# Routed experts: a replacing expert's weights in eight transfers, two under way, instead of two transfers

## The chip, the cores and the metric

The kernel runs on one core of one Trainium2 chip, in one launch. The metric is the device time of an execution in microseconds; the runs of a kernel are given by their median.

## What is computed

The reference is a small transformer of four layers on 8 x 512 = 4096 tokens of width 256, all in float32: attention, feed-forward, attention with a relative bias, feed-forward again. The change is in the feed-forward layer, which runs twice with the same weights. Cut to what matters:

```python
def _L0_ffn_ref(x, Wg, Ws1, Ws3, Ws2, We1, We3, We2):      # 8 routed experts, top 2 of them
    xf = x.reshape(-1, d)                                    # 4096 x 256
    gates = jax.nn.sigmoid(xf @ Wg)
    vals, idx = jax.lax.top_k(gates, 2)
    vals = vals / vals.sum(axis=-1, keepdims=True)
    w = jnp.zeros((T, E)).at[jnp.arange(T)[:, None], idx].add(vals)
    shared = jax.nn.silu(xf @ Ws1) * (xf @ Ws3) @ Ws2
    h = silu(einsum('td,edf->tef', xf, We1)) * einsum('td,edf->tef', xf, We3)   # f = 512
    routed = einsum('tef,efd,te->td', h, We2, w)
    return (shared + routed) / 3
```

The kernel computes for each token the two chosen experts only.

## The kernel before

`build_network` (L2441) runs four stages after one another: `build_attention_a`, `build_ffn` ("f1_"), `build_attention_b`, `build_ffn` ("f2_"). Every matrix product is done in two parts of lower precision, a high and a low one, so an expert's weights stand in DRAM already split: `up_d` holds for each expert 256 rows of 2 parts x 1024 numbers (gate and up side by side, 8 KB a row), `down_d` 512 rows of 2 parts x 256 numbers (2 KB a row). That is 2 MB and 1 MB, 3 MB per expert.

In `build_ffn` the shared expert comes first, together with the routing. The routing sorts the 8192 pairs of token and expert by expert into tiles of 128 rows, 71 tiles at most, each of one expert. The routed part then goes over the tiles in that order:

- GpSimd gathers the 128 token rows of a tile with an indirect DMA (`get_rows`, L1791 to L1802), four tiles ahead into a ring of four buffers.
- TensorE transposes them (`transpose_x`, L2350, its instructions at L2355), multiplies by the expert's gate and up weights (`front`, L2364), transposes the product and multiplies by the down weights (`down`, L2386), two tiles behind.
- ScalarE and VectorE move and split what lies between; VectorE weighs the result (`weigh_y`, L2203).
- GpSimd adds the 128 result rows to the output in DRAM with an accumulating indirect DMA (`add_y`, L1804 to L1814). Before it issues one it waits for the landing of the add before it (L1811), since two tiles can hold the same token.

GpSimd does these in program order: `get_rows` of tile s + 4, then `add_y` of tile s. In `get_rows` it waits among others for TensorE to have read the buffer that it fills.

The weights of four experts fit into the ring in SBUF (`ring`, `SLOTS` = 4). Experts 0 to 3 are loaded during the shared part, one by SP and three by ScalarE, with `load_expert` (L1612): two DMAs, the up matrices (L1614) and the down matrix (L1617), both signalling `w_loaded` of the slot. Experts 4 to 7 replace them. SP does that at the end of its program (L1688 to L1691), for each e in turn: `replace_expert(e)` reads the number of the last tile of expert e - 4, waits until TensorE has finished that tile, and calls `load_expert`; `signal_expert(e)` waits for both DMAs and adds one to `experts_ready`, which TensorE waits for before it uses expert e (L2397). Nothing else stands on SP in that stretch. SP's DMAs, ScalarE's and GpSimd's go through queues of their own (q1, q10 and q0 in the trace) to the same 16 DMA engines.

The lines that set when GpSimd may add:

```python
                wait(pool, y_ready, TILES + s + 1)
                wait_apart(pool, added, 16 * s)
                pool.indirect_dma_start(out=x_out[:, :], in_=y_t[:, r, :], in_offset=None, compute_op=ALU.add,
```

Of the kernel before, what the change touches and what calls it, by code (L numbers as in the profile page):

```python
# [4 lines left out]
F32 = mybir.dt.float32  # L5
# [5 lines left out]
P = 128  # L11
D = 256
KD = D // P
# [7 lines left out]
def wait(eng, sem, value):  # L21

    if not isinstance(value, int) or value > 0:
        eng.wait_ge(sem, value)


def wait_apart(eng, sem, value):

    wait(eng, sem, value)
    if not isinstance(value, int):  # L30
        eng.nop(nofuse=True)
# [1357 lines left out]
FF = 512  # L1389
KF = FF // P  # L1390
# [11 lines left out]
SLOTS = 4  # L1402
# [22 lines left out]
def build_ffn(nc, tag, x_in, Wg, Ws1, Ws3, Ws2, up_d, down_d, x_out, rows_d):  # L1425
# [4 lines left out]
    with ExitStack() as ctx:  # L1430
        def sb(name, shape, dt=F32):
            return ctx.enter_context(nc.sbuf_tensor(tag + name, shape, dt))

        def sem(name):
            return ctx.enter_context(nc.semaphore(tag + name))
# [6 lines left out]
        ring = sb("ring", [P, SLOTS, SLOT_W], F32R)  # L1442
# [70 lines left out]
        def s_raw(f):  # L1513

            return late[:, f % 2 * 3 * D:(f % 2 + 1) * 3 * D]
# [46 lines left out]
        ids_ready = sem("ids_ready")  # L1562
        routed = sem("routed")
        w_loaded = [sem(f"w_loaded{i}") for i in range(SLOTS)]
        experts_ready = sem("experts_ready")
        idx_get_ready = sem("idx_get_ready")
        x_loaded = [sem(f"x_loaded{r}") for r in range(4)]
# [40 lines left out]
        def s_up_raw(f):  # L1608

            return s_raw(f)[:, 0:2 * D].rearrange("p (k g n) -> p k g n", k=KD, g=2)  # L1610

        def load_expert(eng, e):  # L1612
            slot = ring[:, e % SLOTS, :].bitcast(F32)
            eng.dma_start(slot[:, 0:KD * 4 * FF].rearrange("p (k l n) -> p k l n", k=KD, l=2),  # L1614
                          up_d[e * D:(e + 1) * D, :, :].rearrange("(k p) l n -> p k l n", p=P))\
                .then_inc(w_loaded[e % SLOTS], 16)
            eng.dma_start(slot[:, KD * 4 * FF:SLOT_W].rearrange("p (k l n) -> p k l n", k=KF, l=2),  # L1617
                          down_d[e * FF:(e + 1) * FF, :, :].rearrange("(k p) l n -> p k l n", p=P))\
                .then_inc(w_loaded[e % SLOTS], 16)

        @block.sync
        def _(sp):
            def load_tokens(u):
                wait(sp, mv_done, GT * (u - RL + 1))
                sp.dma_start(xn_all[:, GT * u:GT * (u + 1), 0:D], x_in[u * PAIR:(u + 1) * PAIR, :]
                             .rearrange("(a p) n -> p a n", p=P)).then_inc(tokens_loaded[u % RL], 16)

            def load_shared(f):
                wait(sp, s_low_ready, 2 * (f - 1))
                for g, w in enumerate((Ws1, Ws3)):  # L1630
                    sp.dma_start(s_up_raw(f)[:, :, g, :], w[:, f * P:(f + 1) * P].rearrange("(k p) n -> p k n", p=P))\
                        .then_inc(s_loaded[f % 2], 16)
                sp.dma_start(s_raw(f)[:, 2 * D:3 * D], Ws2[f * P:(f + 1) * P, :]).then_inc(s_loaded[f % 2], 16)

            def load_residual(t):
                wait(sp, x_r_stored[t % 4], 16 * (t // 4))
                sp.dma_start(x_r[:, t % 4, :], x_in[t * P:(t + 1) * P, :]).then_inc(x_r_loaded[t % 4], 16)

            def store_sum(t):
                wait(sp, y_ready, t + 1)  # L1640
                sp.dma_start(x_out[t * P:(t + 1) * P, :], x_r[:, t % 4, :]).then_inc(x_r_stored[t % 4], 16)

            def store_rows():
                sp.wait_ge(rows_ready, 1)
                for t in range(0, TILES, 4):
                    sp.dma_start(rows_d[t * P:(t + 4) * P, :].rearrange("(a p) n -> p a n", p=P),
                                 xn_all[:, t:t + 4, :]).then_inc(rows_stored, 16)

            def signal_expert(e):
                sp.wait_ge(w_loaded[e % SLOTS], 2 * 16 * (e // SLOTS + 1))  # L1650
                sp.nop(nofuse=True).then_inc(experts_ready, 1)

            def replace_expert(e):

                end = sp.value_load(ends_int[0:1, e - SLOTS:e - SLOTS + 1], min_val=0, max_val=SLOT_TILES)
                wait_apart(sp, y_ps, end + STEPS)
                load_expert(sp, e)

            load_tokens(0)
            load_tokens(1)  # L1660
            load_shared(0)
            sp.dma_start(w_g[:], Wg.rearrange("(k p) n -> p k n", p=P)).then_inc(wg_loaded, 16)
            load_tokens(2)
            load_tokens(3)
            load_shared(1)
            load_tokens(4)
            load_tokens(5)
            load_shared(2)
            load_tokens(6)
            load_shared(3)  # L1670
            for u in range(7, PAIRS):
                load_tokens(u)
                if u == 8:
                    for t in range(4):
                        load_residual(t)
            sp.dma_start(x_out[T:T + P, :], x_in[0:P, :]).then_inc(spare_stored, 16)
            load_expert(sp, 0)
            for t in range(4, TILES):
                store_sum(t - 4)
                load_residual(t)  # L1680
                if t == 18:
                    store_rows()
                    signal_expert(0)
            for t in range(TILES - 4, TILES):
                store_sum(t)
            for e in range(1, SLOTS):
                signal_expert(e)
            sp.wait_ge(routed, 1)  # L1688
            for e in range(SLOTS, E):
                replace_expert(e)  # L1690
                signal_expert(e)  # L1691
# [145 lines left out]
        def _(act):  # L1837
# [37 lines left out]
            for q in range(STEPS):  # L1875
                silu_shared(q)
                if q < PAIRS:
                    copy_logits(q)
                if q + 3 < PAIRS:
                    normalise(q + 3)  # L1880
                if q + 2 < PAIRS:
                    high(q + 2)
                high_of_hid(q)
                if q == PAIRS:
                    act.wait_ge(gates_ps, PAIRS)
                    nc.scalar.activation(gates[:].rearrange("p t e -> p (t e)"), GATING[:, 0:TILES * E], ACT.Sigmoid)\
                        .then_inc(gates_ready, 1)
                if q == 6 * KF + 2:
                    act.wait_ge(b_ps, 6 * KF)
                    load_expert(act, 1)  # L1890
                if q == 12 * KF + 2:
                    act.wait_ge(b_ps, 12 * KF)
                    load_expert(act, 2)
# [547 lines left out]
def build_network(nc, x, a_w, b_w, f_w, out):  # L2441

    def dram(name, shape):
        return nc.dram_tensor(name, shape, F32).ap()

    x1, x2, x3 = [dram(name, (T + P, D)) for name in ("after_a", "after_f1", "after_b")]
    v_d = dram("a_values", (T + 2 * P, D))
    rs_d = dram("a_row_sums", (TILES * 4, SEQ))
    token_rows = [dram("token_rows" + n, (T + P, ROW)) for n in "12"]
    ext_d = dram("bias_rows", (HEADS, P * EXT))  # L2450
    up_d = dram("experts_up", (E * D, 2, 2 * FF))
    down_d = dram("experts_down", (E * FF, 2, D))
    Wq, bq, Wk, bk, Wv, bv, Wo, bo = a_w
    W_qkv, b_qkv, W_out, b_out, rel_bias = b_w
    with ExitStack() as ctx:
        ext_sb = ctx.enter_context(nc.sbuf_tensor("ext_sb", [HEADS, EXT], F32))
        sems_so_far = build_bias_rows(nc, rel_bias, ext_sb)
        build_attention_a(nc, x, Wq, bq, Wk, bk, Wv, bv, Wo, bo, x1, v_d, rs_d, token_rows, ext_sb, ext_d,
                          f_w[4:7], up_d, down_d, sems_so_far)
    build_ffn(nc, "f1_", x1, *f_w[0:4], up_d, down_d, x2, token_rows[0])  # L2460
    build_attention_b(nc, x2, W_qkv, b_qkv, W_out, b_out, x3, ext_d)
    build_ffn(nc, "f2_", x3, *f_w[0:4], up_d, down_d, out, token_rows[1])
# [24 lines left out]
```

## Time and profile before

| | us |
|---|---|
| median of 3 runs | 2466.07 (2464.19 to 2469.25) |
| the profiled execution | 2457.65 |
| its span, first to last instruction | 2455.9 |
| TensorE busy | 2254.8 (92%) |
| VectorE busy | 1667.8 (68%) |
| ScalarE busy | 1359.5 (55%) |
| GpSimd busy | 1247.3 (51%) |

The span is what lies between the first and the last instruction of the profiled execution. Engines are written PE (TensorE), PEld (TensorE's weight loads), DVE (VectorE), ACT (ScalarE), POOL (GpSimd) and SP (SyncE, which only issues DMAs here); a "q" behind a name is its instruction queue. The first routed part runs from about 740 to 1110 us, the second from about 2080 us to the end. In a row, `a<-b` means that a is written from b.

### The profile page before, as it was taken

Reading aid. Unit: us, or ns where it says so; the run is one execution under the profiler, and the core shown is the slowest. Engines: PE = TensorE matmul, PEld = TensorE weight load, DVE = VectorE, ACT = ScalarE, POOL = GpSimd, SP = SyncE. Lnnn points to the kernel's source line nnn. Section 1 sums busy time; section 2 is a strip of 40 time slices with the busy share of each in tenths; the row PEclk is TensorE's granted clock in tenths of the full one; section 3 lists DMA queues with packets and bytes.
Section 4 is the critical chain, followed back from the end, with each engine's and each line's share of the span. In section 5 each row is a group of like instructions: output and inputs, shape, how many; then the busy total and the mean of one; then the engine's idle time right before and its main releaser. Section 6 shows DMA issues by size and latency. Waiting matters only on the chain. (4 is left out here: it accounts for less than half of the span.)

```text
span 2455.9 us, 64073 instructions
## 1 busy us (share of the span) xinstructions
PE 2254.8 (92%) x17616; PEld 1764.6 (72%) x17617; DVE 1667.8 (68%) x4299; ACT 1359.5 (55%) x3085; POOL 1247.3 (51%) x1561
## 2 busy tenths in 40 slices
PE   6999999969999999984999999999997999999997
PEld 3444444438998888872787777777775999888886
DVE  5888888856674444543888887887885677444453
ACT  4888888856332222221787777777775533322232
POOL 5777777755254555655344333433432334555564
PEclk9999999988999999997999999999998999999999
DMA  3666666654354444335111111111112444444432
GB/s 92 172 170 170 172 171 171 170 159 159 124 163 133 119 103 103 55 49 182 38 36 47 47 43 37 47 43 40 43 47 65 143 157 157 120 103 103 103 54 44
DMA packets 231116, 254.87 MB, mean 104 GB/s; under 512 B 24498, under 2 KB 197042, under 8 KB 226802
## 3 DMA queue, kind: packets, MB, share of 16 engines
q1 hardware_dynamic: 198866, 196.15, 27.4%
q0 software_dynamic: 27264, 37.46, 9.2%
q10 hardware_dynamic: 4800, 18.88, 2.1%
q8 instruction: 104, 1.70, 0.3%
q14 instruction: 82, 0.67, 0.1%
HBM read 135.40 MB, written 82.67 MB: 89 GB/s over the span
## 5 line engine op out<-in xcount | busy, mean ns | idle before, releaser
L2364 PE MATMUL f_bank<-f_ring,f_late_r 128*128 x1704 | 458.3, 404 | 3.6 <-issue 3.6
L1125 DVE CUSTOM_DVE_ANT_0 ab_e_t<-ab_s,ab_toep 128x512 f32<-128x512 f32 x512 | 347.2, 689 | 128.4 <-PE ab_s L1279 127.4
L390 ACT ACTIVATE aa_e_t<-aa_s,aa_neg_max 128x512 f32<-128x512 f32 x512 | 350.0, 706 | 53.2 <-DVE aa_neg_max L459 52.1
L1035 ACT ACTIVATE ab_e_t<-ab_e_t,ab_neg_max 128x512 f32<-128x512 f32 x512 | 363.6, 721 | 21.0 <-DVE ab_neg_max L1125 21.0
L459 DVE TENSOR_REDUCE aa_neg_max<-aa_s 128x1 f32<-128x512 f32 x512 | 334.8, 684 | 35.7 <-PE aa_s L562 31.7
L2364 PEld LDWEIGHTS f_bank<-f_ring,f_late_r 128*128 128x128 f32 x1704 | 301.0, 189 | 60.0 <-issue 7.2
L1287 PE MATMUL ab_et<-ab_ident_r,ab_e_t 128*128 128x128 f32 x2048 | 318.5, 278 | 21.5 <-DVE ab_e_T L1135 19.1
L961 POOL TENSOR_SCALAR ab_parts<-ab_qk 128x512 fp32r<-128x512 f32 x68 | 100.6, 1496 | 443.9 <-DVE ab_qk L1103 443.8
L1287 PEld LDWEIGHTS ab_et<-ab_ident_r,ab_e_t 128*128 128x128 f32 x2048 | 230.9, 141 | 91.2 <-ACT ab_e_t L1035 41.8
L1900 ACT ACTIVATE f_gate<-f_bank 128x512 f32<-128x512 f32 x142 | 84.8, 597 | 355.6 <-PE f_bank L2364 355.6
L2185 DVE TENSOR_TENSOR f_hid_T_low<-f_bank,f_hid_T_high 128x512 fp32r<-128x512 f32 x142 | 98.2, 692 | 263.3 <-ACT f_hid_T_high L1911 263.3
L1279 PE MATMUL ab_s<-ab_k_T,ab_q_apart 128*128 128x512 f32 x512 | 246.9, 483 | 15.6 <-issue 8.1
L562 PE MATMUL aa_s<-aa_qk_T,aa_k_T 128*128 128x512 f32 x512 | 242.2, 516 | 15.5 <-ACT aa_e_t L390 14.1
L1044 ACT ACTIVATE ab_e_T<-ab_et 128x512 f32<-128x512 f32 x256 | 153.1, 598 | 138.6 <-PE ab_et L1287 138.6
L2274 PE MATMUL f_bank<-f_ring,f_shared_w 128*128 128x256 f32 x1536 | 210.9, 287 | 3.2 <-ACT f_gate L1858 3.1
L2274 PEld LDWEIGHTS f_bank<-f_ring,f_shared_w 128*128 128x128 f32 x1536 | 195.5, 193 | 4.5 <-ACT f_gate L1858 3.6
L1800 POOL DMA_INDIRECT f_late<-token_rows,f_idx_get x142 | 144.0, 1014 | 97.6 <-POOL f_idx_get L1798 97.6
L1135 DVE COPY ab_e_T<-ab_et 128x512 f32<-128x512 f32 x256 | 175.5, 686 | 2.5 <-PE ab_et L1287 2.5
L2386 PE MATMUL f_bank<-f_ring,f_hid_T_high 128*128 x1136 | 169.2, 291 | 1.5 <-ACT f_hid_T_high L1911 1.5
L1812 POOL DMA_INDIRECT out_x<-f_late,f_idx_add x71 | 113.9, 1605 | 101.7 <-DMA out_x<-f_late,f_idx_add 49.9
L1812 POOL DMA_INDIRECT after_f<-f_late,f_idx_add x71 | 113.1, 1593 | 100.9 <-DMA after_f<-f_late,f_idx_add 54.3
L562 PEld LDWEIGHTS aa_s<-aa_qk_T,aa_k_T 128*128 128x128 f32 x512 | 94.9, 191 | 82.7 <-ACT aa_e_t L390 60.4
(246 smaller groups left out, 4723.2 us busy)
## 6 DMA issues: line engine op xcount, KB each, us to landing
f_ring<-experts_up SPq DMA_DIRECT2D x10, 2048.0 KB, 8.2
aa_k_T<-aa_qk_T SPq DMA_DIRECT2D x132, 128.0 KB, 2.4
ab_q_apart<-ab_q_T SPq DMA_DIRECT2D x66, 256.0 KB, 3.8
experts_up<-aa_w_split SPq DMA_DIRECT2D x32, 512.0 KB, 3.4
f_ring<-experts_up ACTq DMA_DIRECT2D x6, 2048.0 KB, 8.0
f_ring<-experts_down SPq DMA_DIRECT2D x10, 1024.0 KB, 11.1
aa_w_raw<-in_L_ffn_We SPq DMA_DIRECT2D x33, 256.0 KB, 2.7
token_rows<-f_xn_all SPq DMA_DIRECT2D x16, 518.0 KB, 8.0
```

The lines of the kernel that those rows point to most:

```text
L390: nc.scalar.activation(e_t[:, g, e, :], S[e][:], ACT.Exp, bias=shift, scale=-1.0, accum_out=den[:, g, e:e + 1]).then_inc(exp_done, 1)
L459: nc.vector.tensor_reduce(neg_max[:, 4 * (g % 2) + e:4 * (g % 2) + e + 1], S[e][:], AX.X, ALU.min)\
L562: nc.tensor.matmul(S[e][:], k_T[:, p, e, g * P:(g + 1) * P], qk_T[:, p, e, :, :].rearrange("p c r -> p (c r)"), start=True, stop=True).the ...
L1035: nc.scalar.activation(e_t[:, q, :], e_t[:, q, :], ACT.Exp, bias=neg_max[:, q:q + 1], scale=-1.0)\
L1125: nc.vector.tensor_tensor_reduce(out=e_t[:, s % 8, :], in0=S[(k * 16 + s) % 3][:], in1=toep[:, s, at:at + SEQ], scale=1.0, scalar=3.0e38, ...
L1135: nc.vector.tensor_copy(e_T[:, g % 2, s % 4, :, :], psum_heads(ET[1][:])).then_inc(et_by_dve, 1)
L1279: nc.tensor.matmul(S[(k * 16 + s) % 3][:], q_apart[:, k % 2, s, :], k_T[:, k // IB % 2, s // 2, :], start=True, stop=True).then_inc(s_done, 1)
L1287: last = nc.tensor.transpose(ET[s % 2][:, c * P:(c + 1) * P], e_t[:, s % 8, c * P:(c + 1) * P], ident[:])
L1812: pool.indirect_dma_start(out=x_out[:, :], in_=y_t[:, r, :], in_offset=None, compute_op=ALU.add, out_offset=bass.IndirectOffsetOnAxis(ap=i ...
L2274: last = nc.tensor.matmul(bank[:, 0:PAIR], shared_w[:, up_block(k, w_part, col + f * P)], xn_T(x_part, k, u), start=w_part + x_part + k == ...
L2364: last = nc.tensor.matmul(bank[:], x_T_parts[x_part][:, p, k, :], ring[:, slot, up_weights(k, w_part, col)], start=x_part + w_part + k == ...
L2386: last = nc.tensor.matmul(Y[p][:, 0:D], hid_T_parts[h_part][:, p, k * P:(k + 1) * P], ring[:, slot, down_weights(k, w_part)], start=h_part ...
```

## The change

The replacing experts 4 to 7 are loaded by eight DMAs each: the 2 MB of up matrices in four of 512 KB (128 rows of `up_d`, one of the two parts: 4 KB per row) and the 1 MB of the down matrix in four of 256 KB (128 rows of 2 KB). They signal two new semaphores in turn. From the third on SP waits, before it issues one, for the landing of the one two before it. `signal_expert` waits for both new semaphores. Experts 0 to 3 are loaded as before.

```diff
+        piece_loaded = [sem(f"piece_loaded{i}") for i in range(2)]
...
+        PIECES = 2 * KD + KF
...
             def signal_expert(e):
-                sp.wait_ge(w_loaded[e % SLOTS], 2 * 16 * (e // SLOTS + 1))
+                if e < SLOTS:
+                    sp.wait_ge(w_loaded[e % SLOTS], 2 * 16)
+                else:
+                    for a in range(2):
+                        sp.wait_ge(piece_loaded[a], 16 * (PIECES // 2 * (e - SLOTS + 1)))
                 sp.nop(nofuse=True).then_inc(experts_ready, 1)
 
             def replace_expert(e):
 
                 end = sp.value_load(ends_int[0:1, e - SLOTS:e - SLOTS + 1], min_val=0, max_val=SLOT_TILES)
                 wait_apart(sp, y_ps, end + STEPS)
-                load_expert(sp, e)
+                slot = ring[:, e % SLOTS, :].bitcast(F32)
+                for n in range(PIECES):
+                    if n > 1:
+                        sp.wait_ge(piece_loaded[n % 2], 16 * (PIECES // 2 * (e - SLOTS) + n // 2))
+                    part, half = n // 2, n % 2
+                    if part < KD:
+                        at = (2 * part + half) * 2 * FF
+                        rows = up_d[e * D + part * P:e * D + (part + 1) * P, half, :]
+                        sp.dma_start(slot[:, at:at + 2 * FF], rows).then_inc(piece_loaded[n % 2], 16)
+                    else:
+                        k = n - 2 * KD
+                        at = KD * 4 * FF + k * 2 * D
+                        rows = down_d[e * FF + k * P:e * FF + (k + 1) * P, :, :]
+                        sp.dma_start(slot[:, at:at + 2 * D], rows.rearrange("p l n -> p (l n)"))\
+                            .then_inc(piece_loaded[n % 2], 16)
```

## Rows read from the trace of the kernel before

**Rows 1.** Head of the page of the profiled execution.

```profile
span 2455.9 us, 64073 instructions
```

**Rows 2.** Timeline of SP's queue, second layer: start us, us, engine, line, operation.

```profile
2180.87 0.37 SPq L1614 DMA_DIRECT2D f_ring<-experts_up  x1
...
2227.37 0.37 SPq L1614 DMA_DIRECT2D f_ring<-experts_up  x1
```

**Rows 3.** Chain of waits, second layer, in order of time: start us, us, what.

```profile
2180.19 9.25 DMA out_x<-f_late,f_idx_add
...
2204.57 3.43 DMA out_x<-f_late,f_idx_add
...
2228.49 7.62 DMA out_x<-f_late,f_idx_add
```

**Rows 4.** Timeline of POOL, scatter-adds of both layers: in brackets the idle time before.

```profile
800.45 1.59 POOL L1812 DMA_INDIRECT after_f<-f_late,f_idx_add  x1 [4.28 <-DMA after_f<-f_late,f_idx_add]
...
843.97 1.59 POOL L1812 DMA_INDIRECT after_f<-f_late,f_idx_add  x1 [6.31 <-DMA after_f<-f_late,f_idx_add]
...
2123.74 1.62 POOL L1812 DMA_INDIRECT out_x<-f_late,f_idx_add  x1 [1.06 <-DVE f_w_sel L2200]
...
2190.23 1.61 POOL L1812 DMA_INDIRECT out_x<-f_late,f_idx_add  x1 [6.26 <-DMA out_x<-f_late,f_idx_add]
...
2236.91 1.60 POOL L1812 DMA_INDIRECT out_x<-f_late,f_idx_add  x1 [4.65 <-DMA out_x<-f_late,f_idx_add]
...
2283.65 1.61 POOL L1812 DMA_INDIRECT out_x<-f_late,f_idx_add  x1 [4.68 <-DMA out_x<-f_late,f_idx_add]
...
2294.13 1.61 POOL L1812 DMA_INDIRECT out_x<-f_late,f_idx_add  x1 [1.01 <-DVE f_w_sel L2200]
...
2341.99 1.61 POOL L1812 DMA_INDIRECT out_x<-f_late,f_idx_add  x1 [1.01 <-DMA out_x<-f_late,f_idx_add]
...
2438.26 1.57 POOL L1812 DMA_INDIRECT out_x<-f_late,f_idx_add  x1 [2.71 <-DMA out_x<-f_late,f_idx_add]
```

**Rows 5.** Timeline of PE, both layers: the transposition that opens a tile.

```profile
828.06 0.38 PE L2355 MATMUL f_bank<-f_ident,f_late 128*128 128x128 f32 x2
...
962.79 0.27 PE L2355 MATMUL f_bank<-f_ident,f_late 128*128 128x128 f32 x1
...
2110.60 0.27 PE L2355 MATMUL f_bank<-f_ident,f_late 128*128 128x128 f32 x1
...
2179.01 0.38 PE L2355 MATMUL f_bank<-f_ident,f_late 128*128 128x128 f32 x2
...
2305.46 0.38 PE L2355 MATMUL f_bank<-f_ident,f_late 128*128 128x128 f32 x2
...
2422.78 0.38 PE L2355 MATMUL f_bank<-f_ident,f_late 128*128 128x128 f32 x2
```

**Rows 6.** DMA issues of the whole span: count, KB each, median us to landing.

```profile
f_ring<-experts_up SPq DMA_DIRECT2D x10, 2048.0 KB, 8.2
...
experts_up<-aa_w_split SPq DMA_DIRECT2D x32, 512.0 KB, 3.4
...
aa_w_raw<-in_L_ffn_We SPq DMA_DIRECT2D x33, 256.0 KB, 2.7
...
f_x_r<-after_b SPq DMA_DIRECT2D x32, 128.0 KB, 2.1
```

**Rows 7.** DMA view of 741.8:745.2, 2061:2063, 2182.5:2185.4 and 2185.5:2188.0 us, queues and issues.

```profile
after_f<-f_x_r SPq DMA_DIRECT2D x2, 128.0 KB, 6.5
...
f_x_r<-after_b SPq DMA_DIRECT2D x1, 128.0 KB, 3.6
...
q1 hardware_dynamic: 122, 1.00, 87.3%
...
q1 hardware_dynamic: 100, 0.82, 80.8%
q0 software_dynamic: 92, 0.09, 23.2%
```

## The prediction

> **What bounds the kernel now.** All durations below are from one profiled execution of 2457.65 us (span 2455.9 us [rows 1]); the median of the runs shown is 2466.07 us, 8.4 us more, so the sum is made on the first and carried over as a difference. About 5 us, 0.2%, is what a measurement of this kernel can tell from no change.
>
> I first looked for where the changed transfers stand: the DMA issues of SP in the two routed stages. Each feed-forward layer issues four replacements there, about 46 us apart; two of the eight stand in [rows 2]. A replaced slot is read again only when three more experts have gone by, so nobody is waiting for these weights: the load's own length is off the path. What it could hurt is the other traffic on the 16 DMA engines, the row gathers and scatter-adds that GpSimd issues once per tile.
>
> Next the chain of waits. A scatter-add issued away from a load lands after 3.43 us, one beside a load after 7.62, the worst after 9.25 [rows 3]. Every add waits for the add before it (L1811), and the gather of a later tile stands behind it in GpSimd's program, so a late add delays both.
>
> The timeline of GpSimd shows the price. In an undisturbed stretch ten adds take 47.86 us, 4.786 each, with 1.01 us idle ahead of an add; the add after a load has 4.28 to 6.31 us idle ahead of it [rows 4]. Less 1.01, a load makes GpSimd late by 3.27 and 5.30 us in the first layer (two more of about 3.5, 15.6 us together) and by 5.25, 3.64, 3.67 (and one more of about 3.5, 16.0 us together) in the second.
>
> Is that on the path? The timeline of TensorE, taken at the transposition that opens a tile (L2355), says yes. Undisturbed, 14 tiles take 68.41 us and 24 tiles 117.32 us, 4.886 and 4.888 each. Between those stretches, over the last three loads of the second layer, 24 tiles take 126.45 us, 9.2 more than they need; in the first layer 26 tiles take 134.73 us, 7.7 more [rows 5]. TensorE needs only 0.10 us per tile more than GpSimd, so a GpSimd that is late by 4 us per load regains about 1 us before the next one, and the tiles' gathers come late. At the end it shows once more: an early add starts 13.14 us after its tile's transposition, the last but two starts 15.48 us after [rows 4, 5], another 2.3 us. The first layer ends with the same code, so I take 2.3 there too. The loads thus cost 9.2 + 2.3 = 11.5 us in the second layer and 7.7 + 2.3 = 10.0 in the first: **21.5 us is all that this change can win.**
>
> **The change, part by part.**
>
> *Issues on SP.* Eight DMA issues of 0.37 us [rows 2] in place of two, and six waits between them: some 2.2 us more of issuing per expert, plus the waiting. Behind them on SP stand only signal_expert of the same expert and the next replacement, 46 us off. Cost nothing; the cover is the distance to the expert's first use, three experts, over 100 us.
>
> *Length of the load.* Before, 2 MB land in 8.2 us. A transfer of 512 KB lands in 3.4 us and one of 256 KB in 2.7 elsewhere in this kernel [rows 6]. With two under way at once, four and four of them last between 12.2 us (the pairs do not slow each other) and 24.4 (they do so fully). I take 14: the up half keeps the engines largely busy, the down half does not. Nothing waits for it, but it decides how many adds meet the load: one about every 4.8 us, so the first in the up pieces, a second in the down pieces, perhaps a third.
>
> *How late an add is beside a piece.* This is the unknown, and the trace brackets it. While the 2 MB transfer runs, the add issued at 2180.19 has not one packet on the engines between 2182.5 and 2185.4, though an undisturbed add has landed 3.43 us after its issue; then, in 2.5 us, its 92 packets of 1 KB alternate with 100 of 8 KB [rows 7]. So a newcomer pays twice: it waits for packets taken in ahead of it, and then it takes turns, one for one. Both grow with the packet in front. From the share of 16 engines, an 8 KB packet takes 0.808 × 16 × 2.5 / 100 = 0.32 us. The pieces of an up matrix have rows of 4 KB (half of l), so about 0.16 us as an estimate; the rows of a down piece stay 2 KB.
> The bracket comes from SP's own 128 KB transfers, which like an add put eight packets on each engine and land in 2.1 us [rows 6]: beside 8 KB packets of another queue two of them took 6.5 us (4.4 late), beside 2 KB packets one took 3.6 (1.5 late) [rows 7]. On a line between, 4 KB packets make a newcomer 1.5 + 2.9 × 2 / 6 = 2.5 us late, if they never pause. But pieces do pause: a pair is queued at the start, and each further piece only once one has landed. The add comes 1.1 us after the load's issue (2228.49 after 2227.37 [rows 2, 3]), so its packets arrive when much of the first pair is through. Between 0 and 2.5 I take 1.9, nearer the upper end because up pieces follow closely. For the add in the down pieces, between 0 and 1.5, I take 0.7.
>
> *What of it reaches GpSimd.* An undisturbed add has room: the late one of 9.25 us lets its successor start at 2190.23, 0.79 after it landed [rows 3, 4]; 3.43 + 0.79 = 4.22 against a period of 4.786 leaves 0.57 us. So the first add makes GpSimd 1.9 - 0.57 = 1.3 us late, the second 0.1: 1.4 us per load, 5.6 per layer, against 15.6 and 16.0. With the ends of the bracket it is 0, or 1.9 + 0.9 = 2.8 per load, 11.2 per layer.
>
> **The sum.** From the first load on GpSimd sets the pace until it has caught up, so a microsecond less of lateness is one less of time, until TensorE's 4.888 per tile is the bound: 16.0 - 5.6 = 10.4 of at most 11.5 in the second layer, 15.6 - 5.6 = 10.0 of at most 10.0 in the first. The last load has few tiles behind it to catch up in, so I take 1 us off the first: 10 + 9 = 19 us. The profiled time would be 2438.7 us, the median **2447 us**. The ends of the bracket give 21.5 us (2444.5) and (16.0 - 11.2) + (15.6 - 11.2) = 9.2 us (2456.9).
>
> A rule speaks against the change: the Trainium skill, page "DMA: Bandwidth & Descriptors", section "Rules for kernel authors", asks for 1 MiB or more per DMA and for small transfers to be coalesced, and "Anatomy of one DMA" on that page puts about 2.0 us fixed on each beside bytes over 436 GB/s. By it, an estimate: 2 × (2.0 + 1.2) + 2 × (2.0 + 0.6) = 11.6 us for a load, longer than now and thus beside more adds; the sum above by that length alone would be the same, the third rival below the worse for it.
>
> **The rivals.**
> 1. *Half of it comes back.* The pieces keep the engines as busy as the large transfer, and two adds per load pay the full bracket. For it: the transfers that take turns were fully busy. Against: a pair is replaced only on landing. 5 to 9 us gained, 2457 to 2461 us. Chance 0.13.
> 2. *No change.* Lateness goes by bytes queued ahead, not by packet size; the start of a load still queues 1 MB at once, and the sum over two adds is what one paid before, about 4 us per load. Against: SP's transfer beside 2 KB packets was 1.5 us late, not 4.4 [rows 7]. 2466 us. Chance 0.08. The edit itself does what it says: the third piece waits for the first, so two at most are under way.
> 3. *Slower.* The load is stretched to 16 us and covers three adds, each paying the 2.5 us of unpausing 4 KB packets: 3 × (2.5 - 0.57) = 5.8 us per load against 3.95, over eight loads 15 us more, 2481 us. It decides once three adds are late by more than 3.95 / 3 + 0.57 = 1.9 us each. For it: GpSimd has only 0.10 us per tile to recover. Against: half of the stretched load is 2 KB packets, and pauses. Chance 0.08.
>
> **How the numbers follow.** The forecast has 0.71, rival 1 0.13, both faster: 0.84. Same 0.08, slower 0.08. The range runs from the whole 21.5 us and 1.5 us of scatter between medians (2443) to most of rival 1 (2460) and leaves out the other two, 0.16 together.
>
> **What would show it.** Right: the idle time ahead of the add after a load falls from 4.3 to 6.3 us to about 2 or 2.5, no add lands later than some 6 us, the tiles over the loads come at nearly 4.89 us, the last adds start nearer 13 than 15.5 us after their transposition, and a load lasts 12 to 16 us. The packet step is wrong if an add beside a piece still lands after 7 us or more; the step on the length is wrong if three adds per load are late; and the step from GpSimd to the end is wrong if its lateness falls but the tiles keep their extra 9.2 and 7.7 us.

## The result, and the profile after

| | us |
|---|---|
| before, median of 20 runs | 2469.02 (2464.19 to 2474.6) |
| changed, median of 20 runs | 2464.85 (2454.55 to 2470.14) |
| ratio, with its 95% interval | 0.9977 (0.9969 to 0.9985) |
| forecast | 2447, range 2443 to 2460 |

By the ratio the change makes the kernel 0.23% faster, 5.7 us (2469.02 x 0.0023); the two medians differ by 4.2. The forecast was 19 us, so the direction holds and the size does not; 2464.85 lies outside the range. The three runs of before that the forecast started from lie 3 us lower (2466.07); counted from there the change would stand at 2460.4, still outside.

The profiled execution of the changed kernel took 2459.69 us (span 2457.9), 2 us more than that of before. From the last add of the first layer to the first tile of the second it spent 982.6 us where before spent 976.7; the change touches nothing there, so the two are compared stage by stage and not by their spans.

The DMA issues of the changed kernel answer to [rows 6]: count, KB each, median us from issue to landing.

```profile
f_ring<-experts_up SPq DMA_DIRECT2D x32, 512.0 KB, 5.4
...
f_ring<-experts_down SPq DMA_DIRECT2D x32, 256.0 KB, 3.3
```

A piece of 512 KB lands in 5.4 us, not in the 3.4 of [rows 6]. The windows view gives the DMA engines over one load of either kernel: length, busy time of PE, PEld, DVE, ACT and POOL, granted clock, DMA share, GB/s. Before:

```profile
2180.90:2192.90 12.00, 11.18 (x65) 9.22 (x64) 5.66 (x16) 2.94 (x6) 4.21 (x7) 1.00 0.87 288
```

Changed:

```profile
2187.20:2205.20 18.00, 18.00 (x109) 15.44 (x108) 8.85 (x26) 5.50 (x11) 8.63 (x14) 1.00 0.81 219
```

The load now keeps the engines 81% busy for 18 us where it kept them 87% busy for 12. GpSimd's timeline shows what that does, adds of the second layer, over two loads; [rows 4] is its counterpart (the idle time before an add stands in brackets, 1.01 us when nothing is late):

```profile
2191.04 1.61 POOL L1833 DMA_INDIRECT out_x<-f_late,f_idx_add  x1 [1.62 <-PE f_bank L2376]
2198.66 1.60 POOL L1833 DMA_INDIRECT out_x<-f_late,f_idx_add  x1 [3.84 <-DMA out_x<-f_late,f_idx_add]
2204.07 1.61 POOL L1833 DMA_INDIRECT out_x<-f_late,f_idx_add  x1 [1.62 <-DMA out_x<-f_late,f_idx_add]
...
2239.01 1.60 POOL L1833 DMA_INDIRECT out_x<-f_late,f_idx_add  x1 [2.42 <-DMA out_x<-f_late,f_idx_add]
2244.01 1.61 POOL L1833 DMA_INDIRECT out_x<-f_late,f_idx_add  x1 [1.22 <-DVE f_w_sel L2221]
2249.02 1.60 POOL L1833 DMA_INDIRECT out_x<-f_late,f_idx_add  x1 [1.23 <-DVE f_w_sel L2221]
```

Where one add per load made GpSimd 3.3 to 5.3 us late, three adds do so now: by 0.6, 2.8 and 0.6 us over the first of these loads and by 1.4, 0.2 and 0.2 over the second (the idle time less 1.01). Over all eight loads GpSimd loses 24.6 us, 3.1 per load, where it lost 31.6, 3.9 per load.

And TensorE's timeline, the transposition that opens a tile, beside [rows 5]; the first two rows are of the first layer:

```profile
830.20 0.27 PE L2376 MATMUL f_bank<-f_ident,f_late 128*128 128x128 f32 x1
...
962.75 0.27 PE L2376 MATMUL f_bank<-f_ident,f_late 128*128 128x128 f32 x1
...
2185.30 0.27 PE L2376 MATMUL f_bank<-f_ident,f_late 128*128 128x128 f32 x1
...
2306.75 0.38 PE L2376 MATMUL f_bank<-f_ident,f_late 128*128 128x128 f32 x2
...
2424.12 0.27 PE L2376 MATMUL f_bank<-f_ident,f_late 128*128 128x128 f32 x1
```

The same 24 tiles of the second layer take 121.45 us (126.45 before, 117.3 without a loss), the 26 of the first 132.55 (134.73 before, 127.06 without). The stage from tile 6 to the last add is 1.7 us shorter in the first layer (335.38 to 333.69) and 4.4 in the second (336.93 to 332.56): 6.1 us, close to the 5.7 of the ratio.

The end of a layer has not come back. The last add but two of the second layer still starts 16.14 us after its tile's transposition (15.48 before), that of the first 15.84 (15.65 before):

```profile
2440.26 1.57 POOL L1833 DMA_INDIRECT out_x<-f_late,f_idx_add  x1 [2.81 <-DMA out_x<-f_late,f_idx_add]
```

### The profile page after: what moved, and what is told of

It reads as the page before. It is cut to its first block and busy times, and to the rows that moved or that the text cites. A ratio compares the mean times of both kernels' runs of the same rounds, so it can differ in the third digit from the quotient of the medians.

```text
span 2457.9 us, 64121 instructions
## 1 busy us (share of the span) xinstructions
PE 2258.1 (92%) x17616; PEld 1766.5 (72%) x17617; DVE 1667.3 (68%) x4299; ACT 1360.5 (55%) x3085; POOL 1249.7 (51%) x1561
```

## The experiments

Each was timed in five rounds against the kernel before on the same chip. "Lost" is GpSimd's lateness per load in the profiled execution, summed over the adds beside it from the timeline, as above; two other late spots of 0.9 and 1.3 us per layer, which the kernel without loads has as well, are left out.

**Is there a ceiling of 21.5 us?** `e1_no_load` takes the transfers out:

```diff
                 wait_apart(sp, y_ps, end + STEPS)
-                load_expert(sp, e)
...
```

> Leaves out the transfers of the replacing experts 4 to 7; the tiles of those experts are computed with the weights of experts 0 to 3. Both theories need this ceiling: with no load beside them all adds should land after some 3.4 us, the idle time ahead of an add should stay near 1.0 to 1.1 us over the whole routed stage, tile 6 to tile 70 should take 64 x 4.887 = 313 us in either layer (before: 320.6 and 321.9, changed: 318.4 and 317.0) and the whole kernel should be 21.5 us faster than before (ratio 0.991). Rival: the extra time over those tiles is not the loads' (code loading, the clock); then the tiles keep their time and the ratio is 0.998 or more.

Ratio 0.9922 (0.9909 to 0.9936), 19.2 us. Tile 6 to tile 70 takes 312.6 and 312.8 us, and from tile 6 to the last add the two layers are 10.5 and 10.8 us shorter than before, 21.4 together. The ceiling is where the sum put it.

**Packet size or bytes under way?** `e3_all_at_once` takes the waits between the pieces out; `e2_runs_2k` does so too and cuts the up rows in runs of 2 KB:

```diff
-                    if n > 1:
-                        sp.wait_ge(piece_loaded[n % 2], 16 * (PIECES // 2 * (e - SLOTS) + n // 2))
...
-                        rows = up_d[e * D + part * P:e * D + (part + 1) * P, half, :]
+                        rows = up_d[e * D:(e + 1) * D, part, half * FF:(half + 1) * FF]
```

(the second part in `e2_runs_2k` alone, with the matching place in the ring).

> The changed kernel without the waits between pieces, and with the up matrices moved in runs of 2 KB in place of 4 KB (still four transfers of 512 KB). Theory A (an add beside a load is late by the size of the packets in front of it, and a load that is not stretched meets one add, at most two): the load lasts about 11 to 12 us, the first add is 1.5 us late, the second 0.5 at most; GpSimd loses about 1.2 us per load (3.2 in the changed kernel, 4.0 before), 38.. that is 22 us less over the eight loads than before, so near the ceiling of 21.5 us: ratio 0.992 to 0.994. Theory B (what counts are the bytes queued ahead, and only the limit of two under way helps): with all 3 MB queued at once the first add is late by 4 to 6 us as before; ratio 1.00.

> The changed kernel without the waits between pieces: eight transfers, all under way at once, runs of 4 KB. Theory A: the load lasts 11 to 12 us, the first add is about 2.5 us late (GpSimd 1.9 late), the second hardly: about 2.2 us per load, less than the changed kernel's 3.2, so about 14 us faster than before (ratio 0.994) and about 8 us faster than the changed kernel. Theory B: no limit, no gain: 4 us per load, ratio 1.00.

Both are slower than before: 1.0035 (1.0022 to 1.0047) and 1.0038 (1.0025 to 1.0051); 5.0 and 5.3 us lost per load. Theory A, the packet size, falls. In `e3_all_at_once` the add issued at 2141.95 lands 8.6 us later; the DMA view of 2144.2 to 2147.5 us shows no packet of its queue (q0) on the engines, while 265 packets of SP's queue pass, 235 of them of 4 KB and the rest of 4 bytes:

```profile
q1 hardware_dynamic: 265, 0.96, 99.0%
```

and in `e2_runs_2k`, 2143.8 to 2147.2 us, 495, of which 465 are of 2 KB:

```profile
q1 hardware_dynamic: 495, 0.95, 93.4%
```

By the packet records the first packet of these two adds comes 5.6 us after the issue, where an undisturbed one takes 2.2: 3.4 us of waiting. Over the eight loads the wait is 3.0 to 3.8 us with packets of 2 KB, 2.8 to 3.9 with 4 KB, and 2.5 to 3.3 with the 8 KB of the kernel before. The size of the packets does not set it, and cutting the load smaller without holding it back adds a little.

**Pacing.** `e4_paced` issues one piece per finished tile:

```diff
-                    if n > 1:
-                        sp.wait_ge(piece_loaded[n % 2], 16 * (PIECES // 2 * (e - SLOTS) + n // 2))
+                    if n > 0:
+                        wait_apart(sp, y_ps, end + (STEPS + n))
```

> The changed kernel with another wait between pieces: piece n is issued when TensorE has finished n tiles more, one piece per tile of 4.9 us, in place of on the landing of a piece. Theory A with its phase: an add is issued about 1.1 us after its tile's end and puts its first packet on the engines 2.2 us after that, when a piece issued at the tile's end has moved its bytes (about 1 us to start, 1.3 us of data); so no add is late by more than the 0.57 us that it has room for, GpSimd loses 0 to 0.5 us per load, and the kernel is near the ceiling: 17 to 21 us faster than before (ratio 0.9915 to 0.993). Rival: every add beside a piece is late whatever its phase, by the 1.6 us or so seen in the changed kernel, and now eight adds per load are: 8 x 1 us = 8 us per load, 32 us more than before (ratio 1.013).

Ratio 0.9912 (0.9897 to 0.9926), 21.7 us: the ceiling. One load now lasts 37 us; the first adds beside its pieces start on time:

```profile
2128.01 1.61 POOL L1833 DMA_INDIRECT out_x<-f_late,f_idx_add  x1 [1.27 <-DVE f_w_sel L2221]
2132.85 1.60 POOL L1833 DMA_INDIRECT out_x<-f_late,f_idx_add  x1 [1.06 <-DVE f_w_sel L2221]
```

and SP's timeline shows the first four pieces beside them, issued over 14.9 us:

```profile
2126.44 14.89 SPq L1672 DMA_DIRECT2D f_ring<-experts_up  x4
```

**Is it the phase in the tile, or one transfer at a time?** `e7_paced_late` issues every piece some 1.6 us later in its tile, `e5_one_at_a_time` waits for the landing of the piece just issued, `e2w_two_under_way_2k` is the changed kernel with runs of 2 KB, `e6_two_under_way_8k` has pieces of twice the size (rows of 8 KB), two under way. In `e7_paced_late` this wait stands ahead of every piece, in place of the waits between pieces:

```diff
-                    if n > 1:
-                        sp.wait_ge(piece_loaded[n % 2], 16 * (PIECES // 2 * (e - SLOTS) + n // 2))
+                    wait_apart(sp, a_ps, end + (STEPS + n + 2))
```

In `e5_one_at_a_time`:

```diff
-                    if n > 1:
-                        sp.wait_ge(piece_loaded[n % 2], 16 * (PIECES // 2 * (e - SLOTS) + n // 2))
+                    if n > 0:
+                        sp.wait_ge(piece_loaded[(n - 1) % 2], 16 * (PIECES // 2 * (e - SLOTS) + (n - 1) // 2 + 1))
```

In `e6_two_under_way_8k`:

```diff
-        PIECES = 2 * KD + KF
+        PIECES = KD + 2
...
```

> The changed kernel (two under way) with the up matrices in runs of 2 KB in place of 4 KB. Theory B (an add's first packet waits for the bytes that are queued ahead of it on the engine, whatever the size of the packets): same bytes under way, so the same lateness as in the changed kernel, about three adds per load and 3.2 us of GpSimd per load; ratio 0.996 to 0.999. Theory A (packet size): 1.2 to 2 us per load, ratio 0.992 to 0.994.

> The changed kernel with one transfer under way in place of two. Theory B: at most 32 KB per engine stand ahead of an add, 1.2 us, on average half of that, less the 0.57 us that an add has room for: 0.4 us for each of the five adds that a load of 24 us meets, 2 us per load in place of 3.2, so about 15 us faster than before: ratio 0.993 to 0.996. Rival (what costs is the number of adds that meet a load, each some 1.1 us as in the changed kernel): 5.5 us per load, 12 us slower than before, ratio 1.005.

> The changed kernel with pieces of twice the size: two of 1 MB with rows of 8 KB, two of 512 KB, two under way. Theory B: twice the bytes ahead; both up pieces are under way at once as in the kernel before, so the add after the load's start is 3.3 to 5.3 us late again, and the down pieces cost a little more: 3.5 to 4.8 us per load, ratio 0.999 to 1.004. Rival (the waiting between transfers is what helped, whatever their size): 3.2 us per load, ratio 0.9977 as for the changed kernel.

> The kernel with one piece per tile, but each piece, the first too, is issued some 1.6 us later in its tile: when TensorE has done the gate product that follows the tile's end, in place of at the tile's end. Theory B with the phase: the piece's data then runs from about 2.6 to 3.9 us after the tile's end, and the add's packets come at 3.3: the add is late by 0.6 to 1.5 us, 0.1 to 0.9 beyond its room, and a load has eight such adds: 0.8 to 7 us per load; ratio 0.993 to 1.006, worse than the 0.991 of the piece at the tile's end. Rival (one piece under way per tile is enough, the phase does not matter): 0.991 again.

`e2w_two_under_way_2k`: 0.9964 (0.9950 to 0.9977), 2.8 us lost, inside what bytes under way give and short of what the packet size gives; its interval overlaps that of the changed kernel, so a small help of smaller packets is neither shown nor excluded. `e6_two_under_way_8k`: 0.9985 (0.9975 to 0.9994), 3.9 us lost, as before. `e5_one_at_a_time`: 0.9925 (0.9912 to 0.9937), 0.7 us lost, better than expected: 18 us, near the ceiling. `e7_paced_late`: 0.9912 (0.9899 to 0.9924), a miss of the expectation for the time, which came as its rival had it, though not for the add:

```profile
2133.57 1.60 POOL L1832 DMA_INDIRECT out_x<-f_late,f_idx_add  x1 [1.60 <-DMA out_x<-f_late,f_idx_add]
2138.41 1.61 POOL L1832 DMA_INDIRECT out_x<-f_late,f_idx_add  x1 [1.06 <-DMA out_x<-f_late,f_idx_add]
2143.89 1.60 POOL L1832 DMA_INDIRECT out_x<-f_late,f_idx_add  x1 [1.71 <-DMA out_x<-f_late,f_idx_add]
```

The adds ahead of the first and the last of these rows meet a piece with 192 and 88 of its 512 KB still to move when their first packet is due, and GpSimd is 0.6 and 0.7 us late after them. Few adds cost that much: 1.0 us per load, which is about what GpSimd regains before the next load at 0.10 us per tile. A lateness as small as this costs nothing here, and what reaches the time is the part beyond it.

**Bytes, number of transfers, or the moment?** `e8_half_pieces` halves the pieces of the changed kernel, `e9_one_of_1mb` takes the pieces of `e6_two_under_way_8k` one at a time, with the wait of `e5_one_at_a_time`; `after_again` is the changed kernel beside them. In `e8_half_pieces`:

```diff
-        PIECES = 2 * KD + KF
+        PIECES = 2 * (2 * KD + KF)
...
```

In `e9_one_of_1mb`:

```diff
-        PIECES = 2 * KD + KF
+        PIECES = KD + 2
...
-                    if n > 1:
-                        sp.wait_ge(piece_loaded[n % 2], 16 * (PIECES // 2 * (e - SLOTS) + n // 2))
+                    if n > 0:
+                        sp.wait_ge(piece_loaded[(n - 1) % 2], 16 * (PIECES // 2 * (e - SLOTS) + (n - 1) // 2 + 1))
...
```

> The changed kernel with pieces of half the size: sixteen transfers of 256 and 128 KB (runs of 2 and 1 KB), still two under way. Theory B in bytes: at most 32 KB per engine under way, as with one piece of 512 KB at a time, so no add loses more than GpSimd regains before the next load; ratio 0.991 to 0.994. Rival (it is the second transfer on the queue that an add waits for, whatever its size): as the changed kernel, ratio 0.996 to 0.999.

> One transfer under way at a time, but of twice the size: two of 1 MB with rows of 8 KB, then two of 512 KB. Theory B in bytes: 64 KB per engine under way, as in the changed kernel, so adds are late by 1 to 3 us again: 2 to 3.5 us of GpSimd per load, ratio 0.994 to 0.998. Rival (one under way at a time is enough, whatever its size): at the ceiling, ratio 0.991 to 0.9935.

> The changed kernel once more, beside the two above on the same chip: ratio 0.9977 within its interval (0.9969 to 0.9985), GpSimd late by 12 to 13.5 us per layer over three adds per load.

`after_again`: 0.9978 (0.9969 to 0.9988), 3.3 us lost. Theory B in bytes misses twice: 0.9945 (0.9932 to 0.9957) with 2.8 us lost for `e8_half_pieces`, 0.9909 (0.9893 to 0.9924) with 1.2 us lost for `e9_one_of_1mb`. One at a time being enough, whatever its size, was the rival of `e9_one_of_1mb`, and it came; the rival of `e8_half_pieces` did not. Either the number of transfers counts, or the moment. The last three tell them apart: `e10_down_after_up` is the kernel before with the down transfer held until the up transfer has landed; `e11_paced_late_1mb` holds the pieces of 1 MB so that the add meets them early; `e12_paced_pairs` issues two pieces per tile at its end. In `e10_down_after_up`:

```diff
+                sp.wait_ge(up_loaded, 16 * (e - SLOTS + 1))
                 sp.dma_start(slot[:, KD * 4 * FF:SLOT_W].rearrange("p (k l n) -> p k l n", k=KF, l=2),
...
```

In `e11_paced_late_1mb`:

```diff
-        PIECES = 2 * KD + KF
+        PIECES = KD + 2
...
-                    if n > 1:
-                        sp.wait_ge(piece_loaded[n % 2], 16 * (PIECES // 2 * (e - SLOTS) + n // 2))
+                    wait_apart(sp, a_ps, end + (STEPS + n + 2))
...
```

In `e12_paced_pairs`:

```diff
-                    if n > 1:
-                        sp.wait_ge(piece_loaded[n % 2], 16 * (PIECES // 2 * (e - SLOTS) + n // 2))
+                    if n > 0 and n % 2 == 0:
+                        wait_apart(sp, y_ps, end + (STEPS + n // 2))
```

> The kernel before with one wait more: the 1 MB of the down matrix is issued only when the 2 MB of the up matrices have landed. Theory C (an add waits for what stands in the queue behind the transfer in progress, so one transfer under way costs little): ratio 0.991 to 0.994. Theory D (bytes still to be moved when the add's packets arrive): the add arrives 3.3 us after the load's issue with half of the 2 MB still to go, as before, and is 3 to 5 us late; then the down transfer stretches the load by 3 us: ratio 0.998 to 1.003.

> Two up pieces of 1 MB and two down pieces of 512 KB, one per tile, each issued 1.6 us after the tile's end, so that its data runs from about 2.6 to 5.2 us after it and the add's packets arrive at 3.3, early in it. Theory C: one transfer under way, ratio 0.991 to 0.993. Theory D: some 5 packets of 0.32 us stand ahead and eight more take turns: the add is 2 to 3 us late beside each of the two up pieces, 1 us beside the down pieces: 3 to 5 us per load, ratio 0.996 to 1.001.

> The pieces of the changed kernel, two per tile, both issued at the tile's end: their data runs from about 1.0 to 3.6 us after it, and the add's packets arrive at 3.3 or later. Theory C: two transfers under way, so about the changed kernel's 1 us per add over four adds: ratio 0.997 to 1.000. Theory D: nearly nothing is left to move when the add arrives, 0 to 0.3 us beyond its room: ratio 0.991 to 0.993.

`e10_down_after_up`: 1.0011 (1.0002 to 1.0020), 4.4 us lost. One transfer under way is not enough when it is of 2 MB: the add issued at 2138.04 makes GpSimd 2.8 us late (3.3 to 3.7 before, where the load is issued ahead of the add), and the next one, beside the down transfer, 0.7:

```profile
2145.64 1.60 POOL L1820 DMA_INDIRECT out_x<-f_late,f_idx_add  x1 [3.83 <-DMA out_x<-f_late,f_idx_add]
2151.08 1.61 POOL L1820 DMA_INDIRECT out_x<-f_late,f_idx_add  x1 [1.66 <-DMA out_x<-f_late,f_idx_add]
```

Theory C, the number alone, falls with this run. `e11_paced_late_1mb`: 0.9923 (0.9909 to 0.9937), inside theory C's range, 2.2 us lost, less than theory D's 3 to 5, although single adds make GpSimd up to 2.8 us late. `e12_paced_pairs`: 0.9952 (0.9938 to 0.9965), outside both ranges, 2.8 us lost, more than theory D's nothing: by the packet records the first pair's 256 packets last from 2130.7 to 2134.8, 4.1 us and not 2.6, and the add's packets come at 2133.8, into their end. Theory D, the bytes still to be moved when the add arrives, holds in `e10_down_after_up`, but it had `e12_paced_pairs` ahead of `e11_paced_late_1mb`, and it is the other way round. As a forecast of the time neither theory stands.

**Lost per load against the time.** The runs in one list, us lost per load and ratio:

| | lost | ratio |
|---|---|---|
| one piece per tile (`e4_paced`) | 0 | 0.9912 |
| 512 KB at a time (`e5_one_at_a_time`) | 0.7 | 0.9925 |
| one piece per tile, late (`e7_paced_late`) | 1.0 | 0.9912 |
| 1 MB at a time (`e9_one_of_1mb`) | 1.2 | 0.9909 |
| 1 MB per tile, late (`e11_paced_late_1mb`) | 2.2 | 0.9923 |
| two of 512 KB per tile (`e12_paced_pairs`) | 2.8 | 0.9952 |
| two of 256 KB (`e8_half_pieces`) | 2.8 | 0.9945 |
| two of 512 KB, runs of 2 KB (`e2w_two_under_way_2k`) | 2.8 | 0.9964 |
| **the change: two of 512 KB** | 3.1 | 0.9977 |
| two of 1 MB (`e6_two_under_way_8k`) | 3.9 | 0.9985 |
| before: 2 MB and 1 MB at once | 3.9 | 1 |
| 2 MB, then 1 MB (`e10_down_after_up`) | 4.4 | 1.0011 |
| eight at once, 2 KB and 4 KB | 5.0, 5.3 | 1.0035, 1.0038 |

The order of the one is nearly the order of the other: up to some 1 us per load is regained, beyond it the loss is paid. The two columns are not of the same executions: in `e11_paced_late_1mb` the profiled one took 2450.68 us where the median is 2443.85, so its 2.2 us go with a ratio nearer 0.995.

## Why the prediction was right or wrong

*What bounds the kernel.* Right. Removing the loads' effect wins 19.2 us (`e1_no_load`) or 21.7 us (`e4_paced`); 21.5 had been worked out.

*Issues on SP.* Right: the load may last 37 us (`e4_paced`) and costs nothing by itself.

*Length of the load.* Wrong: 14 us taken, 18 measured, and with that the load meets three adds, not two. The 3.4 us for 512 KB in [rows 6] are of stores of the split weights; a load of 512 KB that is alone under way lands in 4.4 us (`e4_paced`), one of a pair in 5.4. Nor is it the cutting that makes it long: the same eight pieces, all queued at once, take 12.5 to 14.2 us (`e3_all_at_once`), so 4 to 5 us of the 18 come with the waits for landings.

*How late an add is beside a piece.* This step failed in its mechanism. It had lateness grow with the size of the packet in front, on a bracket between 8 KB and 2 KB packets [rows 7]. `e2_runs_2k` and `e3_all_at_once` show a wait of 3.0 to 3.8 and 2.8 to 3.9 us with 2 KB and 4 KB packets, no less than with 8 KB, when 3 MB are queued at once. The row with 2 KB packets that gave 1.5 us was read near the end of a 1 MB transfer: in 2061 to 2063 us its last 0.46 MB move. That this little stood ahead, and not the packets, made its lateness small fits these two runs, but no run tests that transfer itself. The sizes came out near by luck: 1.9 and 0.7 us for the first two adds, 2.6 together, against a mean of 1.4 and 1.5, 2.9 together, over the eight loads.

*What of it reaches GpSimd.* This term was mis-sized: 1.4 us per load taken, 3.1 measured, above the top of the bracket (2.8). The room of 0.57 us rests on a misread row. The 3.43 us of [rows 3] are the part of an add that lies on the chain, up to where VectorE takes over at 2208.00, and not the time to its landing, which was 3.95 us for that add. Over all adds of before the view of the add's line says:

```profile
DMA to landing us min/median/max: 3.6/3.8/9.3
```

3.8 + 0.79 leave 0.2 us of the period of 4.786, and so it is measured: each of the eight late adds of before makes GpSimd late by its own lateness less 0.16 to 0.19 us. Of the 1.7 us per load that the sum lacks, some 0.8 is this room, counted on two adds; some 0.6 is the third add, 0.8 us late in the mean; some 0.3 is the greater lateness of the first two.

*From GpSimd to the end.* Right in the main: 31.6 - 24.6 = 7.0 us less lateness, 6.1 us less time in the two stages, 5.7 in the ratio. But GpSimd does not set the pace from the first load on. The 14 tiles that were taken as undisturbed, 2110.60 to 2179.01, hold a whole load and the add that is late after it,

```profile
2132.12 0.39 SPq L1614 DMA_DIRECT2D f_ring<-experts_up  x1
```

on SP's timeline, on GpSimd's

```profile
2141.92 1.60 POOL L1812 DMA_INDIRECT out_x<-f_late,f_idx_add  x1 [4.46 <-DMA out_x<-f_late,f_idx_add]
```

and TensorE still took 4.886 us per tile over them. The first 3.5 us of a layer's lateness are thus free, which is part of why 31.6 us of lateness cost only 21.5. How much of the cost came by the gathers, which share the engines with the load too, no run told apart.

*The rivals.* What came is the size of the first (5 to 9 us), with the second's point that packet size does not matter (its bytes were no full account either, as `e8_half_pieces` and `e9_one_of_1mb` show) and the stretch of the third (three adds in 16 us), at about half its price per add. They had been put as alternatives; they add up. The rule that was weighed against the change, the Trainium skill's page "DMA: Bandwidth & Descriptors", section "Rules for kernel authors", wants 1 MiB or more per transfer for the highest bandwidth. For the load alone the trace agrees only in part: 11.5 us in two transfers, 12.5 to 14.2 in eight queued at once. For the kernel the measurement differs, since the best runs hold pieces of 512 KB or 1 MB apart. The formula of the Trainium skill's page "DMA: Bandwidth & Descriptors", section "Anatomy of one DMA", is fitted to DMAs that GpSimd issues. The load here, which SP issues, took 18 us and not the 11.6 estimated by it, and 11.6 would have been no longer than the 11.5 of before.

## What to carry to other kernels

A bulk load that nobody waits for can still set the time, through small transfers on a serial chain beside it. Holding it back worked here when one piece of 512 KB or 1 MB was under way at a time, by its landing or by a step of the chain: 18 to 22 us faster than before, where a kernel without the loads is 19. Two under way made three transfers late in place of one and won a quarter of it, and one of 2 MB won nothing. `e5_one_at_a_time` and `e9_one_of_1mb` wait on landings alone. `e4_paced` waits for tile counts, which by its code an uneven routing might never reach; no run tries that.

## What the runs showed of the hardware

- An add's wait for its first packet goes with what is still to move of the load, not with the size of its packets. Take, for all adds beside a load in fifteen runs, the bytes of transfers issued at least 1 us before the first packet is due (2.17 us after the add's issue) that have not reached the engines by then. With 50 to 100 KB of them the median wait is 0.1 us, with 200 to 300 KB 0.4, with 400 to 512 KB 1.0, with 800 to 1100 KB 2.7. Beyond that it does not grow: 2.5 to 3.9 us up to 2.9 MB. This was read off the runs afterwards and tested by none, and what sets the limit stays open.
- The wait is not all of the lateness. With 4 to 192 KB left of one piece the first packet comes at once (2.2 to 2.3 us after the issue in `e7_paced_late`) and the turns alone cost up to 0.9 us. The Trainium skill's page "DMA: Bandwidth & Descriptors", section "Queues, rings and completion order", has each engine take turns between its queues by packets of some 9 to 17 descriptors. The trace behind [rows 7] agrees on the turns but not on their length: one piece of 1 KB follows one of 8 KB, and the pattern repeats every 0.40 us.
- Two transfers of 512 KB issued together move their data in 4.0 to 4.7 us (`e12_paced_pairs`, second layer, with an add or a gather between) where the rate under 2 MB would give 2.6.
- Why two of 256 KB lose 2.8 us per load and one of 1 MB at a time loses 1.2 was not settled. In the former the first packet of several adds comes at once, but further pieces follow and the turns take long: the add issued at 2197.46 has its first packet after 2.2 us and spreads its 128 packets over 3.1 us in place of 1.2. In the latter the first two adds of a load come with 0.2 to 0.4 MB of a piece left in most loads. `e11_paced_late_1mb`, which moves that moment, loses 3.1 us per load in one layer and 1.3 in the other. The moment explains part of it.
